# Expert weights turned by DMA instead of TensorE, norm weights applied to the centred rows

## The edit

The natural layout of a weight block (128 rows of w1 pairs beside 128 rows of w2: 768 columns) becomes a unit; there are 32. ScalarE writes its high part and VectorE its low part into a buffer in SBUF, and one transposing DMA issued by SyncE puts both into the resident place. There are two buffers for loaded and two for split units. Norm weights are no longer multiplied into w1 and the gate weights but into the centred rows, and the scale of the rows falls from 64 to 16. The slots are new: ScalarE and VectorE have four per batch, TensorE none. Padding of the row behind the last expert is issued early. TensorE takes five tiles of the next Gram matrix earlier in batches 1 and 2.

```diff
-U_SCALE = 64.0
+U_SCALE = 16.0
-    FILLS = ((0, 2, 4), (5, 2, 5), (5, 2, 5), (5, 2, 11))
+    FILLS = ((0, 0, 1, 5), (2, 2, 1, 6), (2, 2, 1, 6), (2, 2, 0, 0))
+        weights_in = sb("weights_in", [P, 4 * UNIT])
+        raw = weights_in[:, 0:2 * UNIT].rearrange("p (r n) -> p r n", r=2)
+        natural = weights_in[:, 2 * UNIT:4 * UNIT].bitcast(F16).rearrange("p (r n) -> p r n", r=2)
...
+            def load_unit(n):
+                e, q = divmod(n, C)
+                w1_e = w1.rearrange("e (r c) h -> (e r) (c h)", c=2)
+                sp.dma_start(raw[:, n % 2, 0:O], w1_e[e * D + q * P:e * D + (q + 1) * P, :]).then_inc(
+                    raw_loaded[n % 2], 16)
+                w2_e = w2.rearrange("e d i -> (e d) i")
+                sp.dma_start(raw[:, n % 2, O:UNIT], w2_e[e * D + q * P:e * D + (q + 1) * P, :]).then_inc(
+                    raw_loaded[n % 2], 16)
+            def turn_unit(n):
+                e, q = divmod(n, C)
+                own = W[:, e * WE:(e + 1) * WE].rearrange("p (m q n) -> p m q n", q=C, n=P)
+                sp.wait_ge(w_low, n + 1)
+                sp.dma_start_transpose(own[:, :, q, :], natural[:, n % 2, :]).then_inc(w_turned[n % 2], 16)
...
+            pad(E * REGION)
+            for n in range(UNITS):
+                turn_unit(n)
+                if n + 2 < UNITS:
+                    load_unit(n + 2)
...
             def high_weights(n):
-                e, part_no = divmod(n, 3)
-                act.wait_ge(w_turned, n + 1)
...
-                act.activation(to, bank[6 + n % 2][:, :], ACT.Copy, scale=scale).then_inc(w_high, 1)
+                act.wait_ge(raw_loaded[n % 2], 32 * (n // 2 + 1))
+                wait(act, w_turned[n % 2], 16 * (n // 2))
+                act.activation(natural[:, n % 2, 0:UNIT], raw[:, n % 2, :], ACT.Copy, scale=W_SCALE).then_inc(w_high, 1)
...
             def low_weights(n):
...
                 dve.wait_ge(w_high, n + 1)
...
-                dve.scalar_tensor_tensor(out=low, in0=bank[6 + n % 2][:, :], scalar=scale, in1=high,
-                                         op0=ALU.mult, op1=ALU.subtract).then_inc(w_low, 1)
+                dve.scalar_tensor_tensor(out=natural[:, n % 2, UNIT:2 * UNIT], in0=raw[:, n % 2, :], scalar=W_SCALE,
+                                         in1=natural[:, n % 2, 0:UNIT], op0=ALU.mult,
+                                         op1=ALU.subtract).then_inc(w_low, 1)
...
             def centre(i, j):
-                dve.tensor_scalar(t_of(j), tile_x(i, j), x_mv[:, at, 0:1], None, ALU.subtract).then_inc(t_ready, 1)
+                dve.scalar_tensor_tensor(out=t_of(j), in0=tile_x(i, j), scalar=x_mv[:, at, 0:1], in1=norm_all[:, :],
+                                         op0=ALU.subtract, op1=ALU.mult).then_inc(t_ready, 1)
...
-            def turn_weights(n):
...
             def front(i):        # TensorE
                 attend(i)
-                for n in fills(i, 0):
-                    turn_weights(n)
+                if next_batch:
+                    gram_of(i + 1, range(early))     # early = 5 if i else 0
...
             def front(i):        # VectorE; ScalarE has its slots at the like places
                 for n in fills(i, 0):
                     low_weights(n)
                 attention_added(i, 0)
                 tokens_of(i, 0)
+                for n in fills(i, 1):
+                    low_weights(n)
                 choose(2 * i)
...
                     largest_scores(i + 1)
-                for n in fills(i, 1):
+                for n in fills(i, 2):
                     low_weights(n)
...
                 low_rows(i, 1)
-                if next_batch:
-                    for n in fills(i, 2):
-                        low_weights(n)
+                for n in fills(i, 3):
+                    low_weights(n)
...
-            last_fills = fills(B - 1, 2)
-            for n in last_fills[0:2]:
-                low_weights(n)
             tiles_up_to = tile_sums()
...
```

More of the change, by code:

```diff
@@ L96, in moe_block @@
     CHUNKS = 2 * B
-    W1PART = C * O
-    W2PART = C * D
-    WE = 2 * (W1PART + W2PART)
+    UNIT = O + D
+    UNITS = C * E
+    WPART = C * UNIT
+    WE = 2 * WPART
     SCORE_SCALE = float(D // HEADS) ** -0.5
@@ L103, in moe_block @@
     HALF = [range(TB // 2), range(TB // 2, TB)]
-    FILLS = ((0, 2, 4), (5, 2, 5), (5, 2, 5), (5, 2, 11))
-    assert sum(sum(of) for of in FILLS) == 3 * E and TB == 8 and B == 4
+    FILLS = ((0, 0, 1, 5), (2, 2, 1, 6), (2, 2, 1, 6), (2, 2, 0, 0))
+    assert sum(sum(of) for of in FILLS) == UNITS and TB == 8 and B == 4
     def fills(i, slot):
@@ L148, in moe_block @@
         gate_b_all = sb("gate_b_all", [P, E])
-        norm = sb("norm", [P, C])
-        norm_scaled = sb("norm_scaled", [P, C])
+        norm_all = sb("norm_all", [P, D])
         pow_half = sb("pow_half", [P, B * TB])
@@ L191, in moe_block @@
         stage = sb("stage", [P, TB, ROW])
-        raw1 = sb("raw1", [P, 2, C, O])
-        raw2 = sb("raw2", [P, 2, C, D])
+        weights_in = sb("weights_in", [P, 4 * UNIT])
+        raw = weights_in[:, 0:2 * UNIT].rearrange("p (r n) -> p r n", r=2)
+        natural = weights_in[:, 2 * UNIT:4 * UNIT].bitcast(F16).rearrange("p (r n) -> p r n", r=2)
         cum = sb("cum", [P, 2, E])
@@ L240, in moe_block @@
         gate_rows = gate_rows.bitcast(BF16)
-        gate_parts = raw1[:].rearrange("p r c n -> p (r c n)").bitcast(BF16)
+        gate_parts = weights_in[:, 0:N // 2].bitcast(BF16)
         assert 2 * E == P // 4 and gate_parts.shape[1] == N
         gate_quarters = gate_parts.rearrange("p (t q i e) -> p t q i e", q=4, i=2, e=E)
[L244 to L249, removed]
+        b2_f = weights_in[:, N // 2:N // 2 + D]
+        b2_parts = weights_in[:, N // 2 + D:N // 2 + D + D // 2].bitcast(BF16)
+        wv_raw = weights_in[:, 0:C * D].rearrange("p (c d) -> p c d", c=C)
+        wo_raw = weights_in[:, C * D:2 * C * D].rearrange("p (c d) -> p c d", c=C)
+        gate_raw = weights_in[0:E, 2 * C * D:2 * C * D + D]
+        bias_f = weights_in[0:E, 2 * C * D + D:2 * C * D + D + O]
         bank = [ctx.enter_context(nc.psum_tensor(f"bank{i}", [P, 512], F32)) for i in range(8)]
@@ L311, in moe_block @@
         staged = sem("staged")
-        w_turned = sem("w_turned")
+        w_turned = [sem(f"w_turned{i}") for i in range(2)]
         w_high = sem("w_high")
@@ L386, in _ @@
             sp.dma_start(gate_raw, gate_w).then_inc(setup_loaded, 16)
-            sp.dma_start(norm[:], norm_w.rearrange("(c p) -> p c", p=P),
-                         allow_slow_non_contiguous=True).then_inc(setup_loaded, 16)
+            sp.dma_start(norm_all[:], norm_w.partition_broadcast(P)).then_inc(setup_loaded, 16)
             sp.dma_start(gate_b_all[:], gate_b.partition_broadcast(P)).then_inc(setup_loaded, 16)
@@ L396, in _, with pad @@
             sp.wait_ge(bias_ready, 1)
[L398 to L407, removed]
+            def load_unit(n):
[11 more added lines that the diff above has]
+                sp.dma_start_transpose(own[:, :, q, :], natural[:, n % 2, :]).then_inc(w_turned[n % 2], 16)
+            def pad(at):
+                sp.dma_start(rows[bass.ds(at, T), :].rearrange("(r p) w -> p r w", p=P),
+                             zero_rows[:, :].unsqueeze(1).to_broadcast([P, 2, ROW])).then_inc(pads_written, 16)
+            for n in range(2):
+                load_unit(n)
             sp.wait_ge(zeros_ready, 1)
@@ L412, in _ @@
                              zero_rows[:, 0:D].unsqueeze(1).to_broadcast([P, N // P, D])).then_inc(sums_zeroed, 16)
-            with sp.Fori(1, E // 2) as k:
-                for r in range(2):
-                    load_expert(k * 2 + r, r)
+            sp.wait_ge(consts, 9)
+            pad(E * REGION)
[3 more added lines that the diff above has]
+                    load_unit(n + 2)
             sp.wait_ge(pad_ready, 1)
             pad_at = [sp.alloc_register(f"pad_at{n}") for n in range(LOADS)]
[L420 to L426, removed]
+            for first in range(0, E, LOADS):
+                sp.load(pad_at, pad_row[0:1, first:first + LOADS])
+                for n in range(LOADS):
+                    pad(sp.snap(pad_at[n], min_val=0, max_val=ROW_MAX))
             sp.wait_ge(tables_ready, 1)
@@ L451, in _ @@
                 load_tile(0, c)
-            sp.wait_ge(w_low, 3 * E)
+            for i in range(2):
+                sp.wait_ge(w_turned[i], 16 * UNITS // 2)
             for n in range(P // E):
@@ L583, in _ @@
             pool.tensor_tensor(ffn_bias[:], x_mean_neg[:], ffn_rstd[:], ALU.mult).then_inc(ffn_scales_ready, 1)
-            pool.wait_ge(w_low, 3 * E)
+            for i in range(2):
+                pool.wait_ge(w_turned[i], 16 * UNITS // 2)
             pool.memset(gate_quarters[:, :, 3, 1, :], 0.0).then_inc(gate_parts_zeroed, 1)
@@ L758, in squares_of @@
                     att_var_of(i, HALF[1], 12)
+                for n in fills(i, 1):
+                    high_weights(n)
             def front(i):
```

(46 more changed lines are left out.)

## What the kernel has to compute

```python
# x: [4, 1024, 256]; 16 experts; w1: [16, 512, 256], w2: [16, 256, 256]
x = x + _layernorm(_L0_attn_ref(_layernorm(x), Wq, Wk, Wv, Wo))      # attention over features, 256x256 scores
x = x + _layernorm(_L0_ffn_ref(_layernorm(x), ...))
# _L0_ffn_ref:
t = xf * rsqrt(mean(xf * xf) + EPS) * norm_w
logits = t @ gate_w.T + gate_b
vals, idx = top_k(logits, 4); gates = softmax(vals), scattered to G [4096, 16]
h = einsum('mh,eoh->emo', t, w1) + b1
a, b = minimum(h[..., ::2], 7), clip(h[..., 1::2], -7, 7)
act = a * sigmoid(1.702 * a) * (b + 1)
y = einsum('emi,edi->emd', act, w2) + b2
delta = einsum('me,emd->md', G, y)
```

## The kernel as it stood

| what | value |
|---|---|
| median of three runs | 681.86 us (676.62 to 686.75) |
| the profiled execution, its time / span | 681.95 us / 680.2 us |
| front, about | 0 to 262 us |
| padding and first tile load, about | 262 to 291 us |
| TensorE busy | 548.2 us (81%) |
| VectorE busy | 417.7 us (61%) |
| ScalarE busy | 325.6 us (48%) |
| GpSimd busy | 450.6 us (66%) |

### Its profile

One profiled execution on the slowest core, in us unless ns is written; L12 is line 12 of the kernel. 1 busy time (PEld: TensorE's weight loads), 2 busy tenths in 40 slices (PEclk: granted clock), 3 DMA queues, 4 the chain that ended last, 5 costly groups with the idle time before them and its releaser, 6 DMA issues.

```text
span 680.2 us, 14626 instructions
## 1 busy us (share of the span) xinstructions
PE 548.2 (81%) x3960; PEld 466.9 (69%) x3961; DVE 417.7 (61%) x1105; ACT 325.6 (48%) x766; POOL 450.6 (66%) x365
## 2 busy tenths in 40 slices
PE   4888669766967454189999999999999999984973
PEld 3667458655755353178888888888888888872752
DVE  6656635445563668047666666766676667666586
ACT  0355343535534433135555556555555555555573
POOL 2125637735673677618778887877888888785774
PEclk9899687766968555589999999999999999996897
DMA  8791352443253348879988899887898889802784
GB/s 290 253 356 63 117 170 88 146 150 98 96 182 132 113 153 285 269 125 134 121 117 120 130 135 133 127 118 112 117 134 129 124 127 125 118 1 52 245 281 165
DMA packets 165743, 101.23 MB, mean 149 GB/s; under 512 B 117168, under 2 KB 151360, under 8 KB 165712
## 3 DMA queue, kind: packets, MB, share of 16 engines
q1 hardware_dynamic: 136528, 65.16, 39.5%
q0 software_dynamic: 29184, 35.70, 27.3%
HBM read 26.57 MB, written 57.44 MB: 124 GB/s over the span
## 4 chain that ended last, share of the span: by engine, by line
PE 64%; DVE 12%; DMA 8%; ACT 6%; issue 4%; SPq 3%; POOL 2%; ACTq 0%; DVEq 0%; POOLq 0%
PE bank L1094 29%; PE bank L1120 15%; PE bank L900 5%; PE bank L910 5%; PE bank L962 4%; DMA W<-result_sums 3%; DVE W L1381 3%; DMA result_sums<-wvo,notes 3%; PE bank L981 2%; PE bank L1014 2%; SPq L425 2%; ACT area L638 1%; ACT square_out L673 1%; POOL W L616 1%; ACT W L729 1%
## 5 line engine op out<-in xcount | busy, mean ns | idle before, releaser
L595 POOL DMA_INDIRECT result_sums<-wvo,notes x160 | 260.7, 1629 | 77.3 <-ACT wvo L817 38.3
L1094 PE MATMUL bank<-area,W 128*128 128x256 f16 x1920 | 224.0, 274 | 17.1 <-DMA area<-expert_rows 16.7
L1094 PEld LDWEIGHTS bank<-area,W 128*128 x1920 | 187.7, 98 | 41.4 <-issue 18.4
L552 POOL DMA_INDIRECT expert_rows<-stage,row_i x128 | 127.5, 996 | 48.8 <-issue 35.5
L1120 PE MATMUL bank<-W,area 128*128 x960 | 118.0, 273 | 4.2 <-DVE area L1520 4.2
L1120 PEld LDWEIGHTS bank<-W,area 128*128 128x128 f16 x960 | 93.1, 98 | 17.4 <-issue 6.6
L817 ACT ACTIVATE wvo<-bank,notes 128x256 f32<-128x256 f32 x160 | 67.2, 472 | 70.6 <-DMA result_sums<-wvo,notes 65.5
L1520 DVE SCALAR_TENSOR_TENSOR area<-area 128x512 f16<-128x512 f32 x80 | 55.4, 693 | 63.2 <-ACT area L824 60.9
L833 ACT ACTIVATE area<-bank,wqk 128x256 f32<-128x256 f32 x160 | 67.1, 471 | 36.4 <-PE bank L1094 34.1
L824 ACT ACTIVATE area<-area 128x512 f16<-128x512 f32 x80 | 50.3, 629 | 54.4 <-DVE area L1539 51.4
L1532 DVE TENSOR_SCALAR area<-bank,wqk 128x256 f32<-128x256 f32 x160 | 69.8, 477 | 1.3
(11 more groups left out here) (169 smaller groups left out, 628.6 us busy)
## 6 DMA issues: line engine op xcount, KB each, us to landing
raw<-in_L_ffn_w SPq DMA_DIRECT2D x16, 512.0 KB, 3.7
result_sums<-zero_rows SPq DMA_DIRECT2D x2, 4096.0 KB, 23.2
W<-result_sums SPq DMA_DIRECT2D x32, 256.0 KB, 5.0
expert_rows<-zero_rows SPq DMA_DIRECT2D x17, 288.0 KB, 5.2
X<-in_L_attn_x SPq DMA_DIRECT2D x8, 512.0 KB, 7.9
raw<-in_L_ffn_w SPq DMA_DIRECT2D x16, 256.0 KB, 4.2
out<-W SPq DMA_DIRECT2D x8, 512.0 KB, 3.6
result_sums<-wvo,notes POOLq DMA_INDIRECT x160
```

Of the source, the lines that this page charges most:

```text
L552: pool.indirect_dma_start(rows, bass.IndirectOffsetOnAxis(ap=row_i[:, i % 2, j * TOP + k:j * TOP + k + 1], axis=0), stage[:, j, :], None). ...
L595: pool.indirect_dma_start(sums[c % 2], bass.IndirectOffsetOnAxis(ap=notes[:, c, r, NOTE_TOKEN:NOTE_TOKEN + 1].bitcast(U32), axis=0), y_t[: ...
L1094: last = pe.matmul(to[:, f * T:(f + 1) * T], W[:, bass.ds(at + (w_part * W1PART + h * O + half * D + f * P), P)], utp[:, c, 2 * u_part + h ...
```

## Expected

The prediction took a chain through TensorE, ScalarE and VectorE, batch after batch, to set the front's pace, no engine full. Its sum: 682 + 38 (waits in batches) - 8 (end of front) = 712 us, range 685 to 735.

## On the chip

The kernel now needs 2.4% more time.

The change makes the kernel slower: 700.3 us (median of 4 runs, 695.36 to 702.73) against 683.59 us before (4 runs), a ratio of 1.0245 with a 95% interval of 1.0191 to 1.03, or 16.7 us. The loss is clear of the noise; whether it is more than 2% isn't quite settled, since the interval begins at 1.0191. The profiled execution took 698.45 us, its span 696.7.

The account below looks back on a forecast made before the run.

Parts of the forecast that it names:

- the seam between two batches: Front, between batches: six units in a row hold ScalarE until about 161 us, not 147.9, a loss of 13 us.
- 9 us per two units: Weight units in the front: round trip with two buffers, about 1.9 us transpose issue, 0.9 two loads, 4 landing, plus both engines.
- estimated 0.94 and 1.04: Splits in the front: 0.94 us on ScalarE and 1.04 on VectorE a unit, estimated from the 128x512 forms.
- the loss of the three later batches: Front: 14 us for each of two batches, 10 for the smaller slot, some 38 us in all; following pairs change little.
- the end of the front: Before the steps: padding no longer waits until 262.5; tile loads wait for scatters ending near 280 instead of 287.7, minus 8.
- The case against the forecast: Front: landings hide behind other work, slot 0 saves 3 us in three batches, padding earlier: 665 us; faster given 0.13.
- Engine time hardly falls: ScalarE and VectorE: 48 fills become 32 units of half as much again, so their engine time hardly falls.

## Review

### Why the prediction was right, and which term of its sum was not

- **Main cause.** The changed kernel is slower because ScalarE and VectorE, which work in order, wait inside the batches for weight units (one block of weights each, 32 in all) that make a round trip through two buffers: split into high and low part, issue of the transposing DMA, issue of the loads behind it, landing, next split. With every load and transpose still issued but no split waiting for it (most weights are then missing from the result), the kernel took 653.7 us instead of 700.3; with four buffers instead of two and nothing else changed, 681.0 us. In the profile of the changed kernel ScalarE is idle for 66.3 us in front of its 32 splits, released by the loads.

- **Two large terms stand against each other.** VectorE stages the first rows of the last batch, ready for GpSimd to scatter, at 233.4 us in the kernel before, at 251.2 in the changed kernel and at 203.3 in the changed kernel without waits:

```profile
233.41 1.66 DVE L1367 SCALAR_TENSOR_TENSOR stage<-area,u_rstd,stage 128x256 f16<-128x256 f32 x4
...
251.15 1.67 DVE L1358 SCALAR_TENSOR_TENSOR stage<-area,u_rstd,stage 128x256 f16<-128x256 f32 x4
...
203.33 1.66 DVE L1373 SCALAR_TENSOR_TENSOR stage<-area,u_rstd,stage 128x256 f16<-128x256 f32 x4
```

  So the change without its waits gives 30 us (233.4 - 203.3), and the waits take 48 (251.2 - 203.3). The 30 us are those of the whole change: no transposes on TensorE and in PSUM, new slots, earlier Gram tiles, norm weights on the rows. Of these only the norm weights were run alone; their first rows came at 228.4 us.

- **Right: the seam between two batches; its parts less so.** The prediction had a slot of six units (a place in the program where six are split in a row) hold ScalarE, and with it the next batch's squares, until about 161 us instead of 147.9, from 9 us per two units; they began at 162.7. But a round trip took 7.2 and 7.4 us there, not 9, and the second unit of a pair came 4.8 and 5.1 us behind the first, a delay that the prediction doesn't name; that the sum came out so near is in part luck. ScalarE's slot before had not begun at 142.3 us with five fills, as the prediction reads its row: two of the five had run at 135.9 and 136.5, three followed from 142.3. The splits took 0.84 and 0.96 us (estimated 0.94 and 1.04). In that stretch a unit took 2.9 to 3.7 us of the DMA queue, and its loads landed after 3.7 to 4.1 (medians of the whole run).

- **Mis-sized: the loss of the three later batches, 10, 14 and 14 us ("some 38 us in all").** Up to the routing of the first half batch, the seam and the pairs behind it cost 8.4, 10.0 and 9.4 us in batches 1 to 3, counted from 0 (measured from the last staging of the batch before), not 10, 14 and 14. And between the two stagings of batches 1 and 2 the changed kernel won back 5.8 and 4.1 us, which the prediction left out: from the first routing to the second it takes 15.5 us instead of 19.8 and 19.9. There it begins the Gram matrix earlier and has no transposes on TensorE; which of the two gives the time was not run. Together 17.9, and 17.7 was measured (251.15 - 233.41), not 38. With 18 in place of 38 the sum gives 692 us. The profiled execution took 698.45; in it the steps were 7.4 us longer than before, a term that the sum has at nothing.

- **Right: the end of the front.** The prediction gave 8 us back, because padding no longer waits for the address tables and the scatters of rows set the start of the 80 steps instead. The last scatter is issued 16.2 us later than before (294.53 against 278.29), the first tile load only 10.1 us later (297.82 against 287.70): 6.1 us back.

- **The case against the forecast was too modest.** For landings that hide behind other work the prediction named 665 us; without waits the kernel took 653.7. "Engine time hardly falls" was right (VectorE 417.7 and 417.9 us over the whole kernel), but what the change removes from the batches had cost more than the engines' busy time showed: from one batch's attention to the next's 60.5 us before, 48.4 without waits, 65.3 as changed (mean of two batches each). That it was the chain of transpose, readout and subtraction through two PSUM banks fits this, but was not run alone.

- **Not the cause.** The DMA traffic itself costs at most 2.6 us (653.7 against 651.1 without it). The norm weights on the rows, put alone into the kernel before, gave 680.1 us, a ratio of 0.9956 (0.9905 to 1.0007).

- **Open.** In the pairs of profiles, 10 to 12 us of the loss are there when the steps begin. The steps themselves took 321 to 322 us before and 323 to 329 after; the kernel before with only the norm weights moved to the rows took 331.5 for them in one profile. Whether the change lengthens them isn't settled. TensorE's granted clock, a mean between its levels of 1.2 and 2.4 GHz, was 0.76 of full speed from the attention of batch 1 to that of batch 2 (100 to 160 us before, 105 to 170 changed), and 0.76 and 0.68 in the next such stretch (160 to 220 and 170 to 235). TensorE was busy for 35.1 us of the last one, so I estimate that the lower clock costs less than 4 us there (35.1 x (1 - 0.68 / 0.76)); it was not run apart from the waits.

The Trainium skill, VectorE: DVE Perf Modes, Rules for kernel authors, says to transpose a 128x128 block on TensorE where a PSUM destination will do, and by DMA otherwise. The measured kernels bear that out as built (683.6 against 700.3 us), but not as a rule on the cost of the two ways: without waits the changed kernel, its transposes still issued as DMAs, took 653.7 us against 680.3 in the same comparison.

The Trainium skill, DMA: Bandwidth & Descriptors, Rules for kernel authors, says to issue a DMA early, compute, and wait late, so that the fixed cost overlaps. The runs agree: four buffers, which issue each load two units earlier, took 14 to 19 us off (19.3 by the medians, 14.0 by the two ratios to the kernel before).

### What to carry to other kernels

When work moves from an engine to a DMA, cost the round trip of a buffer, not the bytes: time of the queue plus landing plus the engines' part, divided by the number of buffers, must be below the spacing at which the program asks for units. Here 7.2 to 7.4 us over two buffers is 3.6 to 3.7 us a unit, while a split alone took 0.84 and 0.96. Look at bursts: six units in a row with two buffers wait four times, however idle the DMA is on average. A run with the transfers issued but not waited for, beside one without the transfers, tells waiting from contention in one step.

### What the runs showed of the hardware that was not expected

- DMA engines that went from 1 or 2 tenths busy to 9 did not lengthen the front where nothing waited for the transfers (first product at 254.80 us, 255.55 without them). Landings of the row scatters grew from a median of 2.5 to 4.6 us and 30 transposes of 384 KB took 6.2 us to land (the first two of the same kernel 3.7; two issued one behind the other with the other weight traffic left out 6.0), yet the time rose by 2.6 us.
- A transpose of 384 KB held its queue for about 1.4 us when the queue had been idle and up to 2.9 us right behind loads (1.24 us for 256 KB before the steps). The Trainium skill, Advanced Engine Details and Errata, X-Bar Transpose (TRN2), says that transposing DMAs are as fast as regular ones. For the landing that agrees with the kernel before (4.2 us for 256 KB either way). The time in the queue is another matter: there a transpose of 256 KB took 1.24 us and most plain loads of 256 KB 0.37 to 0.39.
- The 80 steps of the changed kernel took 328.8 us in one profile and 323.3 in another. In the longer one the chain that ended last runs through landings of the scattered results of up to 5.7 us, where the chain of the kernel before (321.4 us) has 3.2 at most and that of the shorter one 2.8.
